# A graph layer's edge loop: one matmul round moved to a VectorE sum, and attribute transfers gated on scatters

### What does this kernel compute?

```python
xs, xv = split(x[dst]); es, ev = split(edge_attr)
s1 = einsum('ea,eb,abc->ec', xs, es, W1) * c1
s2 = einsum('eai,ebi,abc->ec', xv, ev, W2) * c2
v1 = einsum('ea,ebi,abc->eci', xs, ev, W3) * c3
v2 = einsum('eai,eb,abc->eci', xv, es, W4) * c4
messages = concat([(s1 + s2), (v1 + v2)]) @ Wm + bm
agg = segment_sum(messages, src, 50000)
h = x + x + concat([x, agg]) @ Wu + bu
return layernorm(h)
```

### What does the change do?

The eight W2 products of a group are summed in pairs on VectorE before TensorE contracts them. A second, later sum adds tile 14 to tile 6, so `scalars` takes seven tiles and `round_rest` two matmuls. Each edge group thus has seven rounds. The semaphore of the scatters becomes two, one for the first and one for the second scatter of each pair. The two attribute transfers are separate functions; each also waits for the first scatter of a pair: the scalar attributes of group g for the second pair of group g-5, the vector attributes for the first pair of group g-4.

```diff
-ROUNDS = 8
+ROUNDS = 7
 ...
-            def load_e(g):
+            def load_es(g):
                 if at_least(g, 2):
                     sp.wait_ge(multiplied, number(g) * USES - 2 * USES + 4)
+                    hold(sp, sp_passed)
+                if at_least(g, 10):
+                    sp.wait_ge(scattered_a, number(g) * 32 - 5 * 32 + 32)
+                    hold(sp, sp_passed)
                 sp.dma_start(e_sb[g[1] % 2][:, 0:4, :], ...).then_inc(es_in[g[1]], 16)
+            def load_ev(g):
                 if at_least(g, 2):
                     sp.wait_ge(multiplied, number(g) * USES - 2 * USES + 6)
+                    hold(sp, sp_passed)
+                if at_least(g, 9):
+                    sp.wait_ge(scattered_a, number(g) * 32 - 4 * 32 + 16)
+                    hold(sp, sp_passed)
                 sp.dma_start(e_sb[g[1] % 2][:, 4:ET, :], ...).then_inc(ev_in[g[1]], 16)
 ...
                 if live(1):
                     load_src(shift(s, 1))
+                if live(1) and at_least(s, 1):
+                    load_ev(shift(s, 1))
                 if live(2):
-                    load_e(shift(s, 2))
+                    load_es(shift(s, 2))
 ...
-                        pool.wait_ge(scattered, number(g) * 64 + q * 16)
+                        pool.wait_ge(scattered_a, number(g) * 32 + q * 8)
+                        pool.wait_ge(scattered_b, number(g) * 32 + q * 8)
 ...
-                    summed[g[1]][:, q // 2, q % 2 * MW:q % 2 * MW + D], None, compute_op=ALU.add).then_inc(scattered, 16)
+                    summed[g[1]][:, q // 2, q % 2 * MW:q % 2 * MW + D], None, compute_op=ALU.add
+                ).then_inc(scattered_b if q % 2 else scattered_a, 16)
 ...
-            def add_parts(g):
-                dve.wait_ge(multiplied, number(g) * USES + 3)
-                total = prod[g[1] % 2][:, 6:8, :]
-                nc.vector.tensor_tensor(total, total, prod[g[1] % 2][:, 10:12, :], ALU.add).then_inc(parts_added, 1)
+            def add_parts(g, step):
+                dve.wait_ge(multiplied, number(g) * USES + 3 + step)
+                if step == 0:
+                    total, more = prod[g[1] % 2][:, 6:8, :], prod[g[1] % 2][:, 10:12, :]
+                else:
+                    dve.wait_ge(parts_added, number(g) * 2 + 1)
+                    total, more = prod[g[1] % 2][:, 6, :], prod[g[1] % 2][:, 14, :]
+                nc.vector.tensor_tensor(total, total, more, ALU.add).then_inc(parts_added, 1)
 ...
-                    add_parts(s)
+                    add_parts(s, 0)
                     times_xv(s, 2)
+                    add_parts(s, 1)
                     times_y(s)
 ...
-                tile = (0, 1, 2, 3, 6, 7, 14, 15)[k]
-                w = w1_sb[:, k, :] if k < 4 else w2_sb[:, k % 2, :]
+                tile = (0, 1, 2, 3, 6, 7, 15)[k]
+                w = w1_sb[:, k, :] if k < 4 else w2_sb[:, min(k - 4, 1), :]
 ...
             def round_w2(g):
-                pe.wait_ge(parts_added, number(g) + 1)
+                pe.wait_ge(parts_added, number(g) * 2 + 2)
                 for quarter in range(3):
-                    scalars(g, quarter, 3 + quarter, 1, stop=quarter == 2)
+                    scalars(g, quarter, 3 + quarter, 1, stop=quarter > 0)
 ...
             def round_rest(g):
                 scalars(g, 0, 6, 1, stop=True)
-                scalars(g, 1, 7, 1, stop=True)
-                scalars(g, 3, 6, 0).then_inc(rounds, 1)
-                scalars(g, 3, 7, 0, stop=True).then_inc(rounds, 1)
+                scalars(g, 3, 6, 0, stop=True).then_inc(rounds, 1)
```

More of the change, by code:

```diff
@@ L161, in build @@
         x_gathered = [sem(f"x_gathered{u}") for u in range(M1)]
-        scattered = sem("scattered")
+        scattered_a = sem("scattered_a")
+        scattered_b = sem("scattered_b")
         xT_in = [sem(f"xT_in{b}") for b in range(AHEAD)]
@@ L258, in _ @@
                 load_dst((0, b))
-            load_e((0, 0))
+            load_es((0, 0))
+            load_ev((0, 0))
             load_src((0, 0))
@@ L263, in _ @@
                 start_table(k)
-            load_e((0, 1))
+            load_es((0, 1))
+            load_ev((0, 1))
             for k in range(PIECES // 8, PIECES // 2):
@@ L285, in _ @@
                 load_xT(n)
-            sp.wait_ge(scattered, 16 * TILES * n_groups)
+            sp.wait_ge(scattered_a, 32 * n_groups)
+            sp.wait_ge(scattered_b, 32 * n_groups)
             def ahead(n):
@@ L417, in copy_summed @@
                 if at_least(g, 4):
-                    act.wait_ge(scattered, number(g) * 64 - 192)
+                    act.wait_ge(scattered_a, number(g) * 32 - 96)
+                    act.wait_ge(scattered_b, number(g) * 32 - 96)
                 nc.scalar.activation(summed[g[1]][:, :, :], msg_ps, ACT.Copy).then_inc(summed_copied, 1)
@@ L537, in rows @@
                 if at_least(g, 4):
-                    dve.wait_ge(scattered, n * 64 - 192)
+                    dve.wait_ge(scattered_a, n * 32 - 96)
+                    dve.wait_ge(scattered_b, n * 32 - 96)
                 nc.vector.tensor_tensor(row_idx[g[1]][:, :], moved[:, :], src_sb[g[1]][:, :],
```

### What does the profiler show before the change?

The page is one execution under the profiler, slowest core; times in us unless marked ns, Lnnn a source line. Parts: engine busy times, 40 slices in busy tenths (PEclk is TensorE's granted clock), DMA queues, the critical chain, the costliest instruction groups (busy, mean ns, idle before and its releaser), DMA issues.

```text
span 1922.0 us, 35044 instructions
## 1 busy us (share of the span) xinstructions
PE 1660.2 (86%) x11964; PEld 894.9 (47%) x11964; DVE 1549.8 (81%) x1727; ACT 894.5 (47%) x1721; POOL 1079.2 (56%) x837
## 2 busy tenths in 40 slices
PE   5439999999999999999999999999999999378883
PEld 2214444444444444444444444444444444266662
DVE  6347888888888888888888888888888886089994
ACT  1204444444444444444444444444444444168885
POOL 3106666766666666666666666666666665301110
PEclk9779999999999999999999999999999999789997
DMA  9996777777777777777777777777777774799994
GB/s 378 405 377 181 232 232 226 231 230 230 230 228 231 231 230 231 229 230 231 235 234 236 235 237 234 237 225 239 239 234 235 231 230 99 237 361 420 418 412 178
DMA packets 174616, 490.06 MB, mean 255 GB/s; under 512 B 48664, under 2 KB 99096, under 8 KB 149484
## 3 DMA queue, kind: packets, MB, share of 16 engines
q1 hardware_dynamic: 91980, 379.42, 51.6%
q0 software_dynamic: 82304, 109.12, 27.3%
q10 hardware_dynamic: 288, 0.95, 0.2%
HBM read 393.10 MB, written 96.31 MB: 255 GB/s over the span
## 4 chain that ended last, share of the span: by engine, by line
DMA 39%; issue 20%; POOL 20%; PE 11%; DVE 5%; ACT 2%; SPq 1%; POOLq 1%; ACTq 0%; DVEq 0%
DMA agg<-summed,row_idx 25%; POOL agg L324 14%; POOL xg L307 6%; DMA prod<-agg 5%; DMA xg<-in_x_rows,dst_sb 4%; DMA agg<-start_rows 4%; PE ps L648 3%; PE ps L641 2%; DVE stats L585 2%; DVE prod L566 2%; DMA e_sb<-in_e_rep 1%; ACT spread L365 1%; PE ps L694 1%; PE ps L629 1%; PE ps L695 1%
## 5 line engine op out<-in xcount | busy, mean ns | idle before, releaser
L324 POOL DMA_INDIRECT agg<-summed,row_idx x392 | 642.2, 1638 | 448.9 <-DMA agg<-summed,row_idx 294.0
L505 DVE TENSOR_TENSOR prod<-ps,e_sb 128x2048 f32<-128x2048 f32 x294 | 663.7, 2285 | 136.8 <-PE ps L648 132.2
L648 PE MATMUL ps<-prod,packed_sb 128*32 128x512 f32 x3136 | 752.7, 603 | 0.8 <-ACT S_sb L377 0.8
L307 POOL DMA_INDIRECT xg<-in_x_rows,dst_sb x392 | 410.5, 1047 | 179.4 <-issue 117.8
L641 PE MATMUL ps<-prod,packed_sb 128*32 128x512 f32 x2352 | 394.3, 600 | 0.0
L365 ACT ACTIVATE spread<-xg 128x1536 f32<-128x1536 f32 x98 | 145.5, 1485 | 424.1 <-DMA xg<-in_x_rows,dst_sb 413.5
L513 DVE TENSOR_TENSOR prod<-ps,e_sb 128x3072 f32<-128x3072 f32 x98 | 328.1, 3348 | 0.0
L493 DVE TENSOR_TENSOR prod<-ps,e_sb 128x2048 f32<-128x2048 f32 x98 | 223.9, 2285 | 108.6 <-ACT A_sb L371 69.4
L648 PEld LDWEIGHTS ps<-prod,packed_sb 128*32 128x32 f32 x3136 | 148.6, 109 | 156.7 <-issue 156.7
L629 PEld LDWEIGHTS ps<-packed_sb,spread 128*128 128x128 f32 x1176 | 127.3, 143 | 172.2 <-issue 123.6
L377 ACT ACTIVATE S_sb<-ps 128x512 f32<-128x512 f32 x98 | 58.7, 599 | 277.8 <-PE ps L648 277.8
(11 more groups left out here) (62 smaller groups left out, 1748.6 us busy)
## 6 DMA issues: line engine op xcount, KB each, us to landing
e_sb<-in_e_rep SPq DMA_DIRECT2D x98, 1536.0 KB, 7.2
e_sb<-in_e_rep SPq DMA_DIRECT2D x98, 1024.0 KB, 5.6
agg<-start_rows SPq DMA_DIRECT2D x49, 640.0 KB, 17.1
prod<-agg SPq DMA_DIRECT2D x48, 640.0 KB, 10.7
out<-prod POOLq DMA_DIRECT2D x48, 640.0 KB, 7.7
row_sb<-in_src_row SPq DMA_DIRECT2D x98, 256.0 KB
prod<-in_x_t SPq DMA_DIRECT2D x25, 640.0 KB, 11.8
e_sb<-in_x_t SPq DMA_DIRECT2D x24, 640.0 KB, 12.9
```

The costliest lines, as they stand in the source:

```text
L307: nc.gpsimd.indirect_dma_start(xg[g[1] % 2][:, q, :], None, x_rows, bass.IndirectOffsetOnAxis(dst_sb[g[1]][:, q:q + 1].bitcast(U32), 0)).t ...
L324: nc.gpsimd.indirect_dma_start(agg, bass.IndirectOffsetOnAxis(row_idx[g[1]][:, q:q + 1].bitcast(U32), 0), summed[g[1]][:, q // 2, q % 2 * ...
L505: nc.vector.tensor_tensor(prod[g[1] % 2][:, 4 + 4 * i:8 + 4 * i, :].rearrange("p (a b) e -> p a b e", b=2), ps[:, t_bank(g, 1 + i), :].uns ...
L648: return nc.tensor.matmul(ps[32 * quarter:32 * quarter + 32, S_BANK, :], w[:, 32 * half:32 * half + 32], prod[g[1] % 2][:, tile, :], start ...
```

### How long did it take before?

| | before |
|---|---|
| median of 3 runs | 1928.22 us |
| profiled execution, its own time | 1923.78 us |
| span of its profile | 1922.0 us |
| PE busy | 1660.2 us (86%) |
| DVE busy | 1549.8 us (81%) |
| POOL busy | 1079.2 us (56%) |
| ACT busy | 894.5 us (47%) |
| share of the chain that ended last: DMA into agg from summed | 25% |
| the same: POOL at the scatter line | 14% |

### What happened to the run time?

Change in run time: -4.3%.

The changed kernel took 1846.84 us (median of 4 runs, 1842.84 to 1851.74); the kernel before took 1930.3 us beside it. The ratio is 0.9567, with a 95% interval of 0.9536 to 0.9598: 83 us less.

A forecast was written before the change was run, and what follows sets the result against it. The prediction saw three close loops, GpSimd's scatter landings, VectorE and TensorE's slot end, in a 15.85 us period; falling to about 15.2 us over some 95 groups saves 62 us: 1,867, stated as 1,870 us, range 1,835 to 1,925.

The forecast's parts named there:

- Scatters land sooner with the gates: GpSimd's scatter pairs: attribute loads held until a scatter lands stop competing; only 0.7 of 2.88 us waiting per group needed back.
- The loads have slack: Loading queue: the attribute load starts some 5 us later, but its buffer is needed only in the next slot but one.
- The new sum costs VectorE 0.63 us: VectorE, each group: an add half the size of the 1.23 us one costs about 0.63 us more.
- A period of 15.85 us that falls to 15.2 us per group: Edge loop: 0.65 us less per group over some 95 groups, 62 us in all, giving 1,867 us.
- The predicted bound of VectorE: VectorE, each group: without its two waits it would need 14.6 us, with hand-over gaps about 14.8.
- A shorter end of TensorE's slot helps: End of TensorE's slot: two of four scalar matmuls leave the last rounds, 0.86 us less right before VectorE's product.
- The way to the other side: Delayed loads hit the following pair, scatters land no sooner, VectorE pays 0.63 us in half the groups: about 1,958 us; slower: 0.16.

### Why was the prediction right, and where its reasons were not?

**The cause.** The gates, the waits that hold an attribute transfer until a scatter has landed, make the whole gain. With them and the new place of the vector attributes' transfer in the queue, but eight rounds and one sum as before, the kernel took 1843.45 us against 1930.51 us before; the full change took 1846.84 us. With the same order of transfers and no gates none of four runs was under 1950.23 us. Without gates about half of the pairs of scatters (77 of 160 before) shared the DMA engines with an attribute transfer for more than 2 us, and landed 7.89 us after their issue, against 5.11 us for pairs that met none. As a pair may start only when the one before has landed, late pairs held back the gathers behind them, and the slot, the time from one edge group to the next, took 17.5 in place of 14.8 us. Between 200 and 1,500 us of the kernel before, the slot after a group's scatters was late, over 16.3 us, in all 19 cases in which both pairs met a transfer, and in none of the 22 in which neither did. With the gates 0 of 160 pairs met a transfer that long in the full change, and 1 of 160 with the gates alone; 2 of 86 slots were above 16.3 us after the full change, in place of 29 of 81. That it is the sharing, and not only the order of issue, is borne out by a run of the full change without gates and with a quarter of the attribute bytes: it had 1 late slot of 86 and took 1813.99 us.

**Scatters land sooner with the gates: right.** GpSimd's wait for landings fell from 236.1 to 56.3 us between 200 and 1,500 us. It is a smaller shift than the wait suggests: the mean landing went from 6.52 to 5.90 us, but the 95th percentile from 8.74 to 6.80 us. With the gates alone the wait fell only to 140.8 us, at the same time of the kernel, so the size of this wait does not measure the gain. The gate also moves some contention: from a scatter's issue to its first packet it now takes 3.99 us in place of 2.86, while the packets of a pair need 1.91 us from first to last in place of 3.66.

**The loads have slack: right.** VectorE's products waited 12.0 us in all for attributes between 200 and 1,500 us.

**The new sum costs VectorE 0.63 us: nearly.** It is 0.69 us, and 0.82 us with the idle time before it. TensorE's shorter end was put at 0.86 us. The gap-free eight rounds, with the gates alone, took 14.81 us per group, and the 282.67 us that TensorE was busy in a stretch of 300 us after the full change (between 500 and 800 us), over slots of 14.88 us, come to 14.0 us: about 0.8 us.

**A period of 15.85 us that falls to 15.2 us per group: mis-sized, and for a wrong reason.** Predicted were 62 us over the loop and 1,870 us; the loop gave 71 us, the shorter run-out behind it 7 us, and the time was 1846.84 us. I read 15.85 us as one period from which mean waits can be taken, and put the new one at 15.2 us, as if GpSimd needed only 0.7 us of its 2.88 us of waiting back. It was a mixture: 52 of the 81 slots took 14.7 to 15.4 us and the other 29 over 16.3, mostly 17.5. With nearly all the late slots gone the median is 14.86 us and the mean 15.01 us. The predicted bound of VectorE, about 14.8 us, was right; the 0.4 us kept above it were not there in a typical slot. That the sum still came within 24 us of the time is in part luck: it counted a gain from TensorE's shorter end that did not come, and too little from the gates.

**A shorter end of TensorE's slot helps: wrong.** The prediction counted on two matmuls fewer at the end of the slot to free VectorE. Seven rounds with the second sum alone, transfers as before, took 1966.45 us, 1.7% slower than before; beside the gates they changed nothing (1843.45 without, 1846.84 us with). They trade TensorE's bound of 14.81 us for VectorE's of 14.88: after the full change VectorE waited only 16 us between 500 and 1,400 us. Taking the second sum out of the full change saved only 7 us (1839.86 us, a single run), since the gated scatters come every 7.40 us, 14.80 us per group: three bounds lie within 0.1 us of each other.

**The way to the other side: possible, but not with gates.** I named loads that collide with the following pair, at 1,958 us. With the gates nearly no pair met them. Without gates they did: with the new queue order alone, 60 of 160 pairs met a transfer, 5% of the pairs took over 10.04 us to land, and the four runs took 1950.23 to 1993.75 us. Why seven rounds alone are slower than before is shown only so far: 39 of 79 slots were late in place of 29 of 81, and the mean landing was 6.95 us in place of 6.52; what shifts the times at which loads and scatters meet was not tried. TensorE's granted clock was also lower there, 0.97 between 500 and 800 us in place of 1.00 before, and what that cost was not tried either.

### What carries over to other kernels?

Where a chain of small transfers that must land one after the other shares the DMA engines with large loads that have slack, try to tie the start of each load to a landing in the chain: here that was worth 87 us of 1,930 by itself, and moving work between engines beside it nothing. Look at the distances of single slots before taking waits off a mean period: two levels (14.8 and 17.5 us) say that something meets in some slots and not in others. Before shortening one engine's slot, see whether another bound lies right under it; here three did, at 14.80, 14.81 and 14.88 us.

### What did the runs show that I had not expected?

Without gates, a shift in when loads are issued cost much: the fastest of four runs took 1950.23 us with the new queue order alone, 1949.42 us with seven rounds and the second sum alone, and 2004.73 us with both, where the kernel before took 1923.86 to 1935.16 us beside them. With both, the runs spread from 2004.73 to 2097.68 us. With gates the runs of a kernel lay within 9 us.

Cutting the attribute bytes to a quarter without gates left 81 of 160 pairs meeting a transfer, but 7.10 us of landing for those was short enough for even slots, as the others landed in 5.19 us. So a meeting by itself need not slow the loop. In the kernel before, slots were late wherever both pairs of a group met a transfer and took 16.6 us together to land, which is longer than the 14.8 us that the engines need. The new queue order without gates does not fit this count: 39 of 50 slots were late where one pair met a transfer, and none of 6 where both did. What makes its slots late beyond that stays open.
